# Node stage and message stage of a graph network put into one program, with h and its transpose kept on the chip

**Profile.** One profiled execution on the slowest core, in us unless ns is written; L12 is line 12 of the kernel. 1 busy time (PEld: TensorE's weight loads), 2 busy tenths in 40 slices (PEclk: granted clock), 3 DMA queues, 4 the chain that ended last, 5 costly groups with the idle time before them and its releaser, 6 DMA issues. The chain is left out here.

```text
span 1371.8 us, 21858 instructions
## 1 busy us (share of the span) xinstructions
PE 1143.7 (83%) x4757; PEld 519.1 (38%) x4757; DVE 789.1 (58%) x2211; ACT 662.5 (48%) x1643; POOL 799.2 (58%) x673
## 2 busy tenths in 40 slices
PE   5476677786788829967999999999999899699996
PEld 4343333332566614432222222222233333255654
DVE  8388788989533244616555555555566566233454
ACT  2345455445232203325777776777788688111011
POOL 0178888877777704347777776777766563123222
PEclk9778899879899959998999999999999999899998
DMA  8777788778777757959888888888999885212110
GB/s 339 247 116 117 118 134 122 121 108 115 115 117 113 87 170 272 347 196 308 271 262 255 251 256 268 268 260 254 270 287 267 241 265 174 80 53 78 54 41 33
DMA packets 149673, 255.50 MB, mean 186 GB/s; under 512 B 24396, under 2 KB 85965, under 8 KB 148764
## 3 DMA queue, kind: packets, MB, share of 16 engines
q0 software_dynamic: 62512, 136.01, 43.3%
q1 hardware_dynamic: 86060, 107.63, 26.1%
q10 hardware_dynamic: 960, 10.35, 1.9%
HBM read 190.79 MB, written 63.11 MB: 185 GB/s over the span
## 5 line engine op out<-in xcount | busy, mean ns | idle before, releaser
L1307 POOL DMA_INDIRECT gat_ma<-A_scratch,sci x392 | 375.7, 958 | 162.6 <-issue 97.4
L1425 PE MATMUL ps_p_ma<-rhs_ma,lhs_ma 96*128 96x512 f32 x784 | 404.2, 625 | 42.3 <-DVE gat_ma L1329 22.1
L829 POOL DMA_INDIRECT table_scratch<-msg_q,idx_q x204 | 330.0, 1617 | 100.7 <-issue 55.6
L1390 ACT ACTIVATE gat_ma<-gat_ma 128x512 f32<-128x512 f32 x392 | 242.4, 618 | 141.4 <-DVE gat_ma L1329 141.3
L1329 DVE TENSOR_TENSOR gat_ma<-ps_p_ma,gat_ma 128x512 f32<-128x512 f32 x392 | 258.8, 680 | 3.7 <-PE ps_p_ma L1425 3.4
L1425 PEld LDWEIGHTS ps_p_ma<-rhs_ma,lhs_ma 96*128 96x128 f32 x784 | 121.9, 190 | 279.3 <-issue 187.1
L749 PE MATMUL ps_k_d<-kr_d,lw_d 128*128 128x250 f32 (+3 forms) x376 | 153.4, 525 | 74.8 <-DVE M L607 48.9
L1347 DVE TENSOR_TENSOR sumT<-ps_t_ma,sumT 128x128 f32 x264 | 75.0, 284 | 128.6 <-PE ps_t_ma L1444 121.6
L1376 ACT ACTIVATE sq_ma<-drow_ma,nwin 32x128 f32<-32x128 int32 (+1 forms) x264 | 116.0, 440 | 19.5 <-DMA drow_ma<-in_dst_row 19.5
L749 PEld LDWEIGHTS ps_k_d<-kr_d,lw_d 128*128 128x128 f32 x376 | 72.4, 223 | 130.2 <-issue 72.5
L1436 PE MATMUL ps_a_ma<-gat_ma,hot_ma 128*32 128x512 f32 x784 | 104.8, 607 | 3.2 <-ACT gat_ma L1390 3.2
(11 more groups left out here) (152 smaller groups left out, 1367.2 us busy)
## 6 DMA issues: line engine op xcount, KB each, us to landing
rhs_ma<-B_scratch SPq DMA_DIRECT2D x264, 64.0 KB
srow_q<-in_src_row SPq DMA_DIRECT2D x51, 256.0 KB, 4.1
lhs_ma<-in_eaT SPq DMA_DIRECT2D x98, 128.0 KB
table_scratch<-M ACTq DMA_DIRECT2D x3, 3328.0 KB, 17.2
part<-table_scratch SPq DMA_DIRECT2D x15, 640.0 KB, 6.2
win_q<-xk_scratch SPq DMA_DIRECT2D x204, 32.0 KB
A_scratch<-ao SPq DMA_DIRECT2D x25, 256.0 KB, 3.4
B_scratch<-bo SPq DMA_DIRECT2D x25, 256.0 KB, 2.3
```

The costliest lines, as they stand in the source:

```text
L829: pool.indirect_dma_start(table[table_of[i]][:, :], bass.IndirectOffsetOnAxis(ap=idx[:, s:s + 1], axis=0), msg[:, s, :], None, compute_op= ...
L1307: pool.indirect_dma_start(gat[:, t % NGAT, :], None, A_d[:, :], bass.IndirectOffsetOnAxis(ap=sci[:, t:t + 1], axis=0)).then_inc(m_gat[t % ...
L1390: act.activation(gat[:, t % NGAT, :], gat[:, t % NGAT, :], ACT.Relu).then_inc(m_relu, 1)
L1425: pe.matmul(ps_p[:, t % 4, :], lhs[0:SW + EA, t % (4 * NQ), :], rhs[0:SW + EA, b % 8, :], start=True, stop=True).then_inc(m_prod, 1)
```

**Old kernel.**

| what | value |
|---|---|
| time, median of 3 runs | 1370.94 us (1369.71 to 1371.71) |
| profiled execution | 1373.59 us |
| its span | 1371.8 us |
| TensorE busy | 1143.7 us (83%) |
| VectorE busy | 789.1 us (58%) |
| ScalarE busy | 662.5 us (48%) |
| GpSimd busy | 799.2 us (58%) |
| moved by DMA | 255.50 MB |

**Computes.**

```python
h = _layernorm(x + relu(segment_sum(w[:, None] * x[dst], src) @ K + b0))
m_in = concatenate([h[src], h[dst], edge_attr], axis=1)
m = relu(m_in @ eW1 + eb1) @ eW2 + eb2
agg = segment_sum(m, dst)
u = relu(concatenate([h, agg], axis=1) @ nW1 + nb1) @ nW2 + nb2
out = _layernorm(_layer_norm(h + u, gamma, beta))
```

**Patch.** Node stage and message stage become one program. h stays on the chip in the place that x was loaded to, and its transpose overwrites aggd, so that neither is stored nor loaded again. The parts have 1, 2, 3, 4, 5, 5 and 5 blocks, each with two buffers. ScalarE, not VectorE, applies the normalization. The order of products is fixed: A of each block, B of an earlier block after every second one, and the last 14 B at the end; A and B leave through a ring of six buffers. Gathers wait for A's stores alone. The bias of B is a 97th row of ones and of `eb1` in the message product. The weights of the edge features, the first target rows and the first features are loaded within the node stage. The gather ring has 22 places and not 24, and target rows have 8 places and not 16.

```diff
-    NGAT = 24
+    NGAT = 22
+    ND_Q = 2
...
-    hn_d = nc.dram_tensor("h_scratch", (NP, D), F32, kind="Internal").ap()
-    hT_d = nc.dram_tensor("hT_scratch", (D, NP), F32, kind="Internal").ap()
...
+        wab = sb(ctx, "wab", [P, 4, HID])
+        wa, wb = wab[:, 0:2, :], wab[:, 2:4, :]
+
+
+        aggd = sb(ctx, "aggd", [P, NB, D])
+
+
+        M = sb(ctx, "M", [P, NB, DM])
+        flat = M.rearrange("p h c -> p (h c)")
+        PARTS = 2 * TABLES * BPI * D
+        sumT = flat[:, 0:4 * NP].rearrange("p (q n) -> p q n", q=4)
+        h = flat[:, 4 * NP:4 * NP + NB * D].rearrange("p (b c) -> p b c", c=D)
...
+        NR = 6
+        n_st = sems("n_st", NR)
+
+
+        parts = []
+        for n in (1, 2, 3, 4, 5, 5, 5):
+            parts.append((sum(x for _, x in parts), n))
+        NPC = len(parts)
+        part_of = [c for c, (u, n) in enumerate(parts) for _ in range(n)]
+        ab_ops = []
+        for b in range(NB):
+            ab_ops.append(("A", b))
+            if b % 2 and b >= 3:
+                ab_ops.append(("B", (b - 3) // 2))
+        ab_ops += [("B", b) for b in range((NB - 3) // 2, NB)]
...
+        wts = sb(ctx, "wts", [P, 8, HID])
+        nw1 = wts[:, 0:4, :]
+        w2 = wts[:, 4:6, :].rearrange("p a (b n) -> p (a b) n", n=D)
+        nw2 = wts[:, 6:8, :].rearrange("p a (b n) -> p (a b) n", n=D)
...
+                part = flat[:, 0:PARTS].rearrange("p (i r s c) -> p i r s c", i=2, r=TABLES, c=D)
+                ring = wts[:, 0:NR, :]
...
+                        def chunk(c):
+                            u, n = parts[c]
+                            rows = slice(u * P, (u + n) * P)
+                            if c >= 2:
+                                sp.wait_ge(n_acc, c - 1)
+                            for r in range(TABLES):
+                                sp.dma_start(part[:, c % 2, r, 0:n, :], table[r][rows, :].rearrange("(s p) c -> p s c", p=P)
+                                             ).then_inc(n_in[c % 2], 16)
+                            sp.dma_start(h[:, u:u + n, :], a["x"][rows, :].rearrange("(s p) c -> p s c", p=P)).then_inc(n_in[c % 2], 16)
...
+                        def edge_weights():
+                            for g in range(8):
+                                sp.dma_start(rhs[SW:SW + EA, g, :], a["eW1"][2 * D:2 * D + EA, :]).then_inc(m_wc, 16)
+                                sp.dma_start(rhs[SW + EA:SW + EA + 1, g, :], a["eb1"]).then_inc(m_wc, 16)
...
+                        if first_pass:
+                            chunk(0)
+                            chunk(1)
+                            chunk(2)
+                            edge_weights()
+                            for k in range(NQ):
+                                if k < ND_Q:
+                                    dst_rows(k)
+                                features(k)
+                            for i, (z, b) in enumerate(ab_ops):
+                                c = part_of[b]
+                                if z == "A" and b == parts[c][0] and 1 <= c < NPC - 2:
+                                    chunk(c + 2)
+                                sp.wait_ge(n_ev, i + 1)
+                                sp.dma_start((A_d if z == "A" else B_d)[b * P:(b + 1) * P, :], ring[:, i % NR, :]).then_inc(n_st[i % NR], 16)
+                            for r in range(NR):
+                                sp.wait_ge(n_st[r], stored["B"][r])
...
+                        if first_pass:
+                            for c, (u, n) in enumerate(parts):
+                                pool.wait_ge(n_var, c + 1)
+                                if c >= 2:
+                                    pool.wait_ge(n_h, parts[c - 1][0])
+                                pool.tensor_tensor(rstd[:, c % 2, 0:n], vare[:, c % 2, 0:n], half[:, 0:n], ALU.pow).then_inc(n_rs, 1)
+                            for r in range(NR):
+                                pool.wait_ge(n_st[r], stored["A"][r])
...
+                        def sums(c):
+                            u, n = parts[c]
+                            i = c % 2
+                            dve.wait_ge(n_in[i], 16 * (TABLES + 1) * (c // 2 + 1))
+                            for r in range(1, TABLES):
+                                step(dve.tensor_tensor(part[:, i, 0, 0:n, :], part[:, i, 0, 0:n, :], part[:, i, r, 0:n, :], ALU.add))
+                            step(dve.tensor_tensor(part[:, i, 0, 0:n, :], part[:, i, 0, 0:n, :], aggd[:, u:u + n, :], ALU.add))
+                            dve.scalar_tensor_tensor(h[:, u:u + n, :], part[:, i, 0, 0:n, :], 0.0, h[:, u:u + n, :], ALU.max,
+                                                     ALU.add).then_inc(n_acc, 1)
...
+                            sums(0)
+                            spread(0)
+                            for c in range(NPC):
+                                if c + 1 < NPC:
+                                    sums(c + 1)
+                                offset(c)
+                                if c + 1 < NPC:
+                                    spread(c + 1)
+                            dve.wait_ge(n_acc, NPC)
...
+                        def norm(b):
+                            c = part_of[b]
+                            i, z = c % 2, b - parts[c][0]
+                            act.wait_ge(n_nm, c + 1)
+                            act.activation(h[:, b, :], h[:, b, :], ACT.Identity, bias=shift[:, i, z:z + 1],
+                                           scale=rstd[:, i, z:z + 1]).then_inc(n_h, 1)
+
+                        def transposed(b):
+                            act.wait_ge(n_t, b + 1)
+                            act.copy(aggd[:, b, :], ps_t[:, b % 2, 0:2 * P]).then_inc(n_tc, 1)
+
+                        def evacuated(i):
+                            act.wait_ge(n_ab, i + 1)
+                            if i >= NR:
+                                act.wait_ge(n_st[i % NR], 16 * (i // NR))
+                            act.copy(ring[:, i % NR, :], ps_p[:, i % 4, :]).then_inc(n_ev, 1)
...
+                            norm(0)
+                            transposed(0)
+                            norm(1)
+                            for i, (z, b) in enumerate(ab_ops):
+                                if z == "A" and b + 1 < NB:
+                                    transposed(b + 1)
+                                evacuated(i)
+                                if z == "A" and b + 2 < NB:
+                                    norm(b + 2)
...
+                        def heads(i):
+                            z, b = ab_ops[i]
+                            if z == "A":
+                                pe.wait_ge(n_tc, b + 1)
+                            if i >= 4:
+                                pe.wait_ge(n_ev, i - 3)
+                            for c in range(2):
+                                mm = pe.matmul(ps_p[:, i % 4, :], aggd[:, b, c * P:(c + 1) * P], (wa if z == "A" else wb)[:, c, :],
+                                               start=c == 0, stop=c == 1)
+                            mm.then_inc(n_ab, 1)
+
+                        if first_pass:
+                            pe.wait_ge(n_w, 64)
+                            transposes(0)
+                            for i, (z, b) in enumerate(ab_ops):
+                                if z == "A" and b + 1 < NB:
+                                    transposes(b + 1)
+                                heads(i)
+                            pe.wait_ge(n_ev, 2 * NB)
...
-                            pe.matmul(ps_p[:, t % 4, :], lhs[0:SW + EA, t % (4 * NQ), :], rhs[0:SW + EA, b % 8, :],
+                            pe.matmul(ps_p[:, t % 4, :], lhs[0:SW + EA + 1, t % (4 * NQ), :], rhs[0:SW + EA + 1, b % 8, :],
...
-                        sp.dma_start(hT[:, i, :, 0:n * P], hT_v[:, :, rows]).then_inc(f_h[i], 16)
-                        sp.dma_start(deg[:, i, 0:n * P], deg_d[:, rows].broadcast_to([P, n * P])).then_inc(f_h[i], 16)
-                        if c >= 2:
-                            sp.wait_ge(f_y, chunks[c - 1][0])
-                        sp.dma_start(hin[:, i, 0:n, :], hn_d[rows, :].rearrange("(s p) c -> p s c", p=P)).then_inc(f_hin[i], 16)
...
-                                src = (hT if q < 2 else aT)[:, i, q % 2, 0:n * P]
+                                src = aggd[:, u:u + n, q * P:(q + 1) * P] if q < 2 else aT[:, i, q % 2, 0:n * P]
```

More of the change, by code:

```diff
@@ L201, in build @@
         n_w = sem("n_w")
[L202 to L209, removed]
+        wab = sb(ctx, "wab", [P, 4, HID])
[6 more added lines that the diff above has]
+        h = flat[:, 4 * NP:4 * NP + NB * D].rearrange("p (b c) -> p b c", c=D)
         first_layer = ExitStack()
         bias = sb(first_layer, "bias", [P, D])
+        base_i = sb(first_layer, "base_i", [P, NG], I32)
+        base = sb(first_layer, "base", [P, NG])
+        first_b = sb(first_layer, "first_b", [P, n_tiles])
+        src_c = sb(first_layer, "src_c", [P, n_tiles])
         tri = sb(first_layer, "tri", [P, P])
```

(184 more changed lines are left out.)

63 lines of the change are left out of this document (20 added, 43 removed).

**Outcome.** The kernel now needs 3.5% more time.

The change makes the kernel slower: 1418.68 us (median of 4 runs, 1416.3 to 1424.43) against 1371.33 us before, a ratio of 1.0347 with a 95% interval of 1.0313 to 1.038.

The account below looks back on a forecast made before the run. Alternating loads, adds and products bound the node stage, ending near 639 us, not 607; with the shorter gap messages start near 647 instead of 625, a warmer clock returns 2 us: about 20 us slower, 1390 us, range 1375 to 1403.

Parts of the forecast that it names:

- this chain: Node stage: loads wait for stores, products, transpose and next part's adds, so loads, adds and products alternate; stage ends near 639 us.
- block 15 at TensorE: Node stage: four steps of loads, adds and products bring this block to TensorE near 585 us.
- the gap: Between node stage and first message product: 18 us cut to one copy, store and window load, about 8 us.
- a warmer clock: Start of the messages: the shorter gap leaves the clock warmer, which gives back 2 us.
- the length of one link of the chain: Node stage: a five-block part needs about 19.5 us, loads 7 to 8, adds 6.0, rest some 5.5.
- The 16 weight loads: Node stage: standing ahead of the fourth part, at 0.64 us an issue, they push it to about 510 us.
- what is left behind the last wait: Node stage from block 15 on: 30 products and ten transposes, 54 us, so the stage ends near 639 us.
- The message loop and the last stage: After the node stage: both stay as long as they are.
- The other side, 1351 us: Node stage: loads run ahead of TensorE, products end by 598 us, messages start near 606; chance of faster 0.13.

**Why the prediction had the direction and missed the size.**

**The main cause, shown.** The node stage became 54 us longer (118.85 to 172.96 us in the two profiles) because SyncE issued the loads of the last four parts behind stores that wait for the parts before. With these loads alone moved to where their buffers are free, the node stage took 135.59 us, 37.4 of the 54 us less, and the kernel 1383.02 us instead of 1418.68 us, still 1.0% above the kernel before (ratio 1.0103, interval 1.0061 to 1.0146). The prediction had named this chain: a part's loads stand behind stores, the stores behind the transposes, the transposes behind the offset, which VectorE forms only after it has added the next part. Direction and mechanism were right, with one link named too late: the loads stand ahead of the store of a part's first A and wait for the store before it, at 571.21 us that of B of block 3, whose operands had been ready since 519 us; TensorE's fixed order holds that product behind the transposes of block 10. 20 us were forecast and 47 us measured, outside the range given (1375 to 1403 us).

The Trainium skill, page "DMA: Bandwidth & Descriptors", section "Rules for kernel authors", says to issue a DMA early, compute, and wait for it late. The trace agrees: the same transfers moved ahead gave back 37.4 us of the node stage, and what came to overlap was the whole transfer of some 10 us, where the page speaks of the fixed setup cost.

**Where the missing 26 us lie.** The two profiles differ by 46.1 us and not by 20. Counted from the stage's first load, the forecast had block 15 at TensorE after 96.7 us (585 less 488.35); it came after 109.3, 12.7 us more. From there to the last copy it had 54 us; the trace has 63.7, 9.7 more. The message loop, forecast as unchanged, took 7.7 us more, the gap 2.4 us more than forecast, 2 us for a warmer clock didn't come, and the last stage took 1.1 us more. An earlier start of the node stage, which nobody forecast, took 9.3 us off. So it is luck that block 15 came close to the forecast 585 us (588.37).

**First step that failed: the length of one link of the chain.** Forecast were 19.5 us for a part of five blocks: 7 to 8 us of loads, 6.0 us of adds, 5.5 us for the rest. Measured were 24.5 and 24.2 us (522.83 to 547.36 to 571.59). The adds were right. The loads took 10.0 us from issue to the first add (547.36 to 557.40), and 9.6 us for four blocks: the forecast read 6.5 to 7.3 us for two tables of three and hardly added anything for the third and for x. It took the time of two transfers for that of all four, but the DMA engines had no room left: they were busy 0.97 of those 10 us and moved 319 GB/s, 2.6 MB of it the part's loads. The trace of the kernel before had shown this for its first five blocks, also 2.6 MB: 9.25 us at 283 GB/s, DMA busy 0.92.

```profile
488.35:497.60 9.25, 0.00 (x0) 0.00 (x0) 1.49 (x1) 0.00 (x0) 0.02 (x1) 0.50 0.92 283
```

The rest took 8.2 us, 2.7 more than forecast, mainly because behind each wait the clock was low: eight matmuls took 5.84 us (from 564.71), where the same eight take 3.60 us once the work is steady. The granted clock (third figure from the end) was at the lower level, 1.2 of 2.4 GHz, in the first 2.8 us behind the wait and at the upper level in the steady stretch:

```profile
564.20:567.00 2.80, 2.77 (x5) 1.50 (x6) 1.65 (x10) 0.37 (x1) 1.00 (x1) 0.50 0.00 0
573.90:577.40 3.50, 3.50 (x11) 1.53 (x10) 0.00 (x0) 1.46 (x3) 0.00 (x0) 1.00 1.03 348
```

Over the stage it was 0.81, 0.90 before the change. The prediction priced these products at full clock though it had put them behind long waits itself.

The Trainium skill, page "TensorE: Matmul & The Clock Gate", section "HAM oscillation — how this bites in real kernels", describes that: waits for DMA between groups of products let the clock drop, so each group starts slow. The trace agrees, with 5.84 against 3.60 us behind a wait of 8.98 us, which was a wait for a normalization that itself stood behind the loads.

The 16 weight loads, forecast to push the fourth part's loads back, weren't what held them: the weights were issued by 496.4 us, and these loads at 502.58, right behind the store of A of block 0 at 502.18.

**Second step that failed: what is left behind the last wait.** The prediction had 54 us for 30 products and ten transposes from block 15 on. From the transposes of block 15 at 588.37 us to the last copy at 652.02 us the trace has 63.7 us. The prediction took the products to follow each other at 1.71 us. But ScalarE, which now normalizes, did block b+2 only behind the copy of A of block b, so at every second block TensorE waited 1.17 us for it, five times; and the first twelve matmuls there ran slowly again, 2.57 and 5.42 us against 1.88 and 3.60 in the steady rhythm. With this order turned round alone the stage lost 7.6 us; turned round in the kernel whose loads were moved, it took off 10.0 us, and that kernel took 1374.33 us, level with the kernel before (ratio 1.002, interval 0.9997 to 1.0043).

**The gap was nearly right.** From the last copy to the first message product 8 us were forecast and 10.4 measured, 17.8 before. As forecast, the gathers didn't end it; TensorE waited 10.42 us for the first window of B. The 2 us for a warmer clock weren't given back: the granted clock was 0.83 from 640 to 680 us, and from the first message product to the first transposes of sums it took 17.8 us, 17.0 before the change.

**The message loop and the last stage were to stay as long as they were.** The last stage did (187.8 and 188.9 us), so taking away the loads of h and its transpose won nothing there. The message loop went from 554.4 to 562.1 us in the profiles, but the same loop took 556.0 to 558.6 us in the three kernels that differ in the node stage alone, and 557.7 us with the old number of target rows and a shorter gather ring. Of the 7.7 us, 5.0 are longer waits of TensorE for edge features (6.6 us against 1.6 us before). Why these came late, and how much of it is chance, stays open.

**The other side, 1351 us,** rested on loads that run ahead of TensorE. With them moved ahead the stage ended at 617.5 us and not at 598: 25.4 us of waits behind the first block were left, 6.7 ahead of block 1, whose part's offset waits for the adds of the next one, and some 15 in thirteen waits of 1.17 us for the normalization.

**Not forecast and not explained:** in the profile after the change the node stage starts 9.3 us sooner. The program ahead of it is the same but for one load and the placing of buffers. In the four changed versions tried it started at 480.3 to 485.5 us. The times of the unchanged kernel spread over 13.6 us in 13 runs, so a part of this may be scatter; a version with the placing alone wasn't tried.

**What to carry to other kernels.**

A queue that issues loads and stores in one fixed order turns every wait of a store into a wait of the load behind it. When stages are merged, look in the trace at the time from one load's issue to the next and compare it with the work of one part: if it is the longer one, the loads belong ahead of the stores, where only their buffer holds them. Read the DMA share from issue to landing, not over the stage, before pricing a load. And price the work behind a wait at the low clock, and a copy that moves to another engine by its place in that engine's order, not by its length.

**What the runs showed of the hardware.**

While a part's loads ran the DMA engines were all but full, and between two parts' loads nearly idle. Four loads of 2.6 MB in all, issued in 2.4 us, took 10.0 us until the first add; in that time the DMA engines were busy 0.97 and moved 319 GB/s, the loads and some stores of A and B. From the first add to the next loads, 14.1 us, they were busy 0.18. So the mean DMA share of the stage, 0.54 against 0.79 before the change, hides that the DMA engines had little left to give while loads ran. What could be won was the idle time between them: with the loads moved ahead the stage's share was 0.68.

Behind 8.98 us without work TensorE was granted the lower of its two clock levels (0.50, 1.2 GHz, from 564.20 to 567.00 us), and the same eight 128x512 fp32 matmuls took 5.84 us instead of 3.60 us.
